# Expert stage of a four-layer tower: two pairs of PSUM banks for the w1 products that run ahead, the gating's SiLU after the second unit, and a lead of eight units

## Chip, cores and metric

One core of one Trainium2 chip runs the whole tower in one launch. The metric is the device time of an execution in microseconds (us). Three runs of the kernel before took 1651.43, 1655.74 and 1656.33 us, so the median is 1655.74 us.

## The reference, cut to what matters

The tower has four sublayers, each added to its input and layer-normalised: a token mixer, a selective scan, a gated mixture of experts, windowed attention, and a routed feed-forward net. The change lies in the mixture of experts:

```python
logits = x @ gate_w + gate_b                      # 16 experts per token
probs = softmax(logits); top_probs, top_idx = top_k(probs, 2)
top_probs = top_probs / sum(top_probs)
dispatch = sum(one_hot(top_idx) * top_probs)      # two non-zero gates per token
h1, h2 = x @ w1[e], x @ w2[e]                     # for all 16 experts, 64 -> 128
hidden = silu(h1) * h2
out = sum over e of dispatch[e] * (hidden @ w3[e])  # 128 -> 64
```

All 16 experts are computed for every token; the gate of an expert that was not chosen is zero.

## The kernel before, in words

Eight batch rows are worked in four pairs; one pair holds two rows of 1024 tokens, one row on partitions 0 to 63 and the other on 64 to 127. A Python loop over the pairs writes out the instruction stream of each engine by hand; nothing is reordered, so each engine's order is the order of the program, and semaphores hold the engines together.

In the expert stage of a pair there are 32 units (`FFN_UNITS`): 16 experts for each of two chunks of 512 tokens. TensorE has four steps for unit j:

- `first(j)` (products at L592): w1 times x into PSUM banks 0 and 1, after the SiLU of unit j-1 (wait at L589).
- `second(j)` (L603): w2 times the gated x into banks 2 and 3, after the `hidden` product of unit j-1.
- `expert_out(j)` (L611): w3 times hidden, accumulated in bank 4 or 5.
- `spread_gate(j)` (L622): the gates of one expert, spread over the 64 partitions of each row into bank 6 or 7.

ScalarE takes the SiLU of banks 0 and 1 for each unit (L898) into a ring of 11 SBUF slots. VectorE multiplies x with the spread gate (L1133, `gate`) and the SiLU with banks 2 and 3 (L1126, `multiply`).

Before the units can be gated, VectorE works out the gates: L1142 to L1154 find the two largest logits, L1155 to L1158 the second choice. For the two gate values it needs one SiLU of the difference of the logits, which ScalarE takes at L901 behind the SiLU of unit `TOP_LATE` = 4. L1161 waits for that, and L1161 to L1170 end the gates (`gates_ready`). TensorE meanwhile runs `first` of the first `LEAD` = 10 units, then waits for `gates_ready`, transposes the gates (L632, eight products into banks 6 and 7), and ScalarE copies them out (L904) behind the SiLU of unit LEAD-1. Then TensorE spreads the gates of units 0 and 1 and enters the loop:

```python
for j in range(FFN_UNITS + 1):
    if j + LEAD < FFN_UNITS: first(j + LEAD)
    if j < FFN_UNITS: second(j)
    if j == NORM_EARLY: norm(1, range(NN // NC))
    if j: expert_out(j - 1)
    if j + 2 < FFN_UNITS: spread_gate(j + 2)
```

So the first 22 turns of the loop hold a `first`, and the later ones do not. In the text "the lead" is the stretch from `first(0)` to the first `spread_gate`. SyncE loads the routed weights of the last sublayer (L327, into `steps`) during the lead; nothing in the expert stage reads or writes `steps`.

Of the kernel before, what the change touches and what calls it, by code (L numbers as in the profile page):

```python
# [11 lines left out]
ACT = mybir.ActivationFunctionType  # L12
# [6 lines left out]
CH = 512  # L19
# [11 lines left out]
FFN_UNITS = NC * NX  # L31
NORM_EARLY = FFN_UNITS - 5
SILU_RING = 11
LEAD = 10
TOP_LATE = 4

UNITS = NC * NT
UNIT_BANK = (0, 2, 6)
# [43 lines left out]
def build_tower(nc, i, out):  # L82
    with ExitStack() as ctx:
        def sb(name, shape, dt=F32):
            return ctx.enter_context(nc.sbuf_tensor(name, shape, dt))

        sem = {n: ctx.enter_context(nc.semaphore(n)) for n in PER}
# [36 lines left out]
        w12 = sb("w12", [P, 2, NX, HID])  # L124
# [33 lines left out]
        h = [even, odd, even, odd, even]  # L158
# [39 lines left out]
        ps = ctx.enter_context(nc.psum_tensor("ps", [P, 8, CH], F32))  # L198

        def banks(k, n=2):  # L200
            return ps[:, k:k + n, :].rearrange("p a b -> p (a b)")
# [41 lines left out]

        def dt_neg(g):
            return sq if g else scratch[:, 2]

        def silu_slot(j):
            k = j % SILU_RING
            tile = scratch[:, 3 + k] if k < 9 else work[:, 3 * (k - 9) * T:(3 * (k - 9) + 1) * T]
            return tile.rearrange("p (g t) -> p g t", g=2)  # L250
# [4 lines left out]
        def x_gated(j):  # L255
            return scratch[:, 2, (j % 2) * CH:(j % 2 + 1) * CH]

        def ffn_in(l, g):
            return scratch[:, 2 * l + g]
# [19 lines left out]
        def at(pair, name, n):  # L279

            return pair * PER[name] + n
# [138 lines left out]
        def _(pe):  # L420
# [8 lines left out]
            for pair in range(PAIRS):  # L429
                mm = pe.matmul  # L430
# [18 lines left out]
                for t in range(NT):  # L449
                    m = mm(ps[:, 6 + t // 4, (t % 4) * P:(t % 4 + 1) * P], xT[:, t * P:(t + 1) * P], wvo_bd[:, :],  # L450
                           start=True, stop=True)
# [19 lines left out]
                for n in range(UNITS):  # L471
                    c, s = divmod(n, NT)
# [4 lines left out]
                    for g in range(2):  # L477
                        half = slice(D * g, D * g + D)
                        m = mm(ps[half, 4 + c, :], vw[:, s, half], scratch[:, n % 4, g * CH:(g + 1) * CH],
                               start=(s == 0), stop=(s == NT - 1))  # L480
# [6 lines left out]
                for c in range(NC):  # L487
                    pe.wait_ge(sem["h0_ready"], at(pair, "h0_ready", c + 1))
                    for lag in range(LAGS):
                        for g in range(2):  # L490
                            half = slice(D * g, D * g + D)
                            m = mm(ps[:, 2 * g + c, :], in_x[half, lag, :],
                                   padded_even[half, PAD + c * CH - lag:PAD + c * CH - lag + CH],
                                   start=(lag == 0), stop=(lag == LAGS - 1))
                    m.then_inc(sem["xin_ps"], 1)
                    for g in range(2):
                        half = slice(D * g, D * g + D)
                        m = mm(ps[:, 4 + 2 * g + c, :], in_z[half, :], h[0][half, c * CH:(c + 1) * CH],
                               start=True, stop=True)
                    m.then_inc(sem["z_ps"], 1)  # L500
                for g in range(2):
# [3 lines left out]
                    for c in range(NC):  # L505
                        m = mm(ps[:, SEL_BANK[g] + c, :], selT[:, :], xc[:, g, c * CH:(c + 1) * CH], start=True, stop=True)
                    m.then_inc(sem["sel_ps"], 1)
                    for c in range(NC):
                        m = mm(ps[:, DT_BANK[g] + c, :], w_dt[:, :], xc[:, g, c * CH:(c + 1) * CH],
                               start=True, stop=True)  # L510
# [67 lines left out]
                for t in range(NT):  # L578
                    pe.wait_ge(sem["h_ready"], at(pair, "h_ready", t * P // NCH + 1))
                    m = mm(ps[:, 6, t * 2 * NX:(t + 1) * 2 * NX], h[1][:, t * P:(t + 1) * P], gate_bd[:, :],  # L580
                           start=True, stop=True)
                m.then_inc(sem["logit_ps"], 1)

                def first(j):

                    c, e = divmod(j, NX)
                    pe.wait_ge(w12_loaded, 16 * 4)
                    if j:
                        pe.wait_ge(sem["silu_ready"], at(pair, "silu_ready", j))  # L589
                    for g in range(2):  # L590
                        half = slice(D * g, D * g + D)
                        m = mm(ps[:, g, :], w12[half, 0, e, :], h[1][half, c * CH:(c + 1) * CH], start=True, stop=True)  # L592
                    m.then_inc(sem["h1_ps"], 1)

                def second(j):

                    e = j % NX
                    pe.wait_ge(sem["x_gated"], at(pair, "x_gated", j + 1))
                    if j:
                        pe.wait_ge(sem["hidden"], at(pair, "hidden", j))  # L600
                    for g in range(2):
                        half = slice(D * g, D * g + D)
                        m = mm(ps[:, 2 + g, :], w12[half, 1, e, :], x_gated(j)[half], start=True, stop=True)  # L603
                    m.then_inc(sem["h2_ps"], 1)
# [21 lines left out]
                for c in range(NC):  # L626
                    mm(ps[:, 4 + c, :], ident, h[1][:, c * CH:(c + 1) * CH], start=True, stop=True)
                for j in range(LEAD):
                    first(j)
                pe.wait_ge(sem["gates_ready"], at(pair, "gates_ready", 1))  # L630
                for t in range(NT):
                    m = mm(ps[:, 6 + t // 4, (t % 4) * P:(t % 4 + 1) * P],  # L632
                           gates4[:, t].rearrange("p r x -> p (r x)"), ident_bf[:, :], start=True, stop=True)
# [4 lines left out]
                for j in range(FFN_UNITS + 1):  # L638
                    if j + LEAD < FFN_UNITS:
                        first(j + LEAD)  # L640
                    if j < FFN_UNITS:
                        second(j)
                    if j == NORM_EARLY:
                        norm(1, range(NN // NC))
                    if j:
                        expert_out(j - 1)
                    if j + 2 < FFN_UNITS:
                        spread_gate(j + 2)
# [61 lines left out]
                for w in range(NW):  # L710
                    for a in range(2):
                        m = mm(ps[D * a:D * a + D, 4 + w // 8, (w % 8) * D:(w % 8 + 1) * D],
                               h[2][:, w * WS:(w + 1) * WS], by_parity[:, :, a, :], start=True, stop=True)
# [22 lines left out]
                for c in range(NC):  # L736
                    pe.wait_ge(sem["h_ready"], at(pair, "h_ready", 2 * NN + NN // NC * (c + 1)))
                    for g in range(2):
                        mm(ps[:, 2 * g + c, :], fiT[:, g, :], h[3][:, c * CH:(c + 1) * CH],
                           start=True, stop=True).then_inc(sem["f_in_ps"], 1)  # L740
                pe.wait_ge(sem["w_routed"], at(pair, "w_routed", PER["w_routed"]))
                for l in range(LAYERS):
                    for c in range(NC):
                        for g in range(2):
# [3 lines left out]
                            for t in range(c * HT, (c + 1) * HT):  # L748
                                m = mm(ps[:, base + c, (t % HT) * P:(t % HT + 1) * P], w_ring[:, l, g, t, 0:HID],  # L749
                                       ffn_in(l, g)[:, t * P:(t + 1) * P], start=True, stop=True)  # L750
# [4 lines left out]
                for c in range(NC):  # L755
                    pe.wait_ge(sem["l1_first"], at(pair, "l1_first", c + 1))
                    pe.wait_ge(sem["l1_second"], at(pair, "l1_second", c + 1))
                    for g in range(2):
                        m = mm(ps[D * g:D * g + D, 4 + c, :], foT, ffn_in(2, g)[:, c * CH:(c + 1) * CH],
                               start=False, stop=True, skip_group_check=True)  # L760
# [5 lines left out]
        def _(act):  # L766
# [15 lines left out]
            for pair in range(PAIRS):  # L782
# [59 lines left out]
                def dt_size(g):  # L842
                    act.activation(dt_neg(g), banks(DT_BANK[g]), ACT.Abs, bias=v("dt_b")).then_inc(sem["dt_read"], 1)

                def exp_dt(g):
                    act.wait_ge(sem["dt_read"], at(pair, "dt_read", g + 1))
                    act.activation(dt_neg(g), dt_neg(g), ACT.Exp, scale=-1.0).then_inc(sem["dt_exp"], 1)

                def log_dt(g):
                    act.wait_ge(sem["dt_exp"], at(pair, "dt_exp", g + 1))  # L850
                    act.activation(dt_neg(g), dt_neg(g), ACT.Ln, bias=v("one")).then_inc(sem["dt_ln"], 1)
# [42 lines left out]
                for j in range(FFN_UNITS):  # L894
                    act.wait_ge(sem["h1_ps"], at(pair, "h1_ps", j + 1))
                    if j >= SILU_RING:
                        act.wait_ge(sem["hidden"], at(pair, "hidden", j - SILU_RING + 1))
                    act.activation(silu_slot(j), ps[:, 0:2, :], ACT.Silu).then_inc(sem["silu_ready"], 1)  # L898
                    if j == TOP_LATE:
                        act.wait_ge(sem["top_diff"], at(pair, "top_diff", 1))  # L900
                        act.activation(g2[:, :], g1[:, :], ACT.Silu).then_inc(sem["top_silu"], 1)  # L901
                    if j == LEAD - 1:
                        act.wait_ge(sem["gatesT_ps"], at(pair, "gatesT_ps", 1))
                        act.activation(gatesT, banks(6), ACT.Copy).then_inc(sem["gatesT_sb"], 1)  # L904
# [51 lines left out]
                for l in range(LAYERS):  # L956
                    name = "l0_ps" if l == 0 else "l1_ps"
                    for c in range(NC):
                        act.wait_ge(sem[name], at(pair, name, 2 * c + 1))
                        for t in range(c * HT, (c + 1) * HT):  # L960
                            m = act.activation(ffn_in(l + 1, 0)[:, t * P:(t + 1) * P],
                                               ps[:, (4 if l == 0 else 0) + c, (t % HT) * P:(t % HT + 1) * P],
                                               ACT.Relu, bias=w_ring[:, l, 0, t, HID:HID + 1])
# [376 lines left out]
```

## Time and profile before

| | |
|---|---|
| profiled execution, device time | 1655.36 us |
| its span, first to last instruction | 1653.6 us |
| mean granted TensorE clock | 0.930 |
| busy TensorE / VectorE / ScalarE / GpSimd | 85% / 65% / 42% / 25% |
| median of three runs | 1655.74 us |

The profile is of one execution. PE is TensorE's products, PEld its weight loads, DVE VectorE, ACT ScalarE, POOL GpSimd, SP SyncE's queue. A float32 product is two instructions, so one `first`, `second` or `expert_out` (two products) shows as four instructions ("x4") and one `spread_gate`, in bfloat16, as two. The granted clock is a share of 2.4 GHz: 1.00 is that level and 0.50 is 1.2 GHz. The four pairs run one after the other; the rows are mostly of the last, whose lead begins at 1436.96 us of the span.

### The profile page before, as it was taken

Reading aid. Unit: us, or ns where it says so; the run is one execution under the profiler, and the core shown is the slowest. Engines: PE = TensorE matmul, PEld = TensorE weight load, DVE = VectorE, ACT = ScalarE, POOL = GpSimd, SP = SyncE. Lnnn points to the kernel's source line nnn. Section 1 sums busy time; section 2 is a strip of 40 time slices with the busy share of each in tenths; the row PEclk is TensorE's granted clock in tenths of the full one; section 3 lists DMA queues with packets and bytes.
Section 4 is the critical chain, followed back from the end, with each engine's and each line's share of the span. In section 5 each row is a group of like instructions: output and inputs, shape, how many; then the busy total and the mean of one; then the engine's idle time right before and its main releaser. Section 6 shows DMA issues by size and latency. Waiting matters only on the chain. (4 is left out here: it accounts for less than half of the span.)

```text
span 1653.6 us, 16757 instructions
## 1 busy us (share of the span) xinstructions
PE 1409.3 (85%) x5750; PEld 572.7 (35%) x5770; DVE 1080.9 (65%) x1253; ACT 691.3 (42%) x979; POOL 415.6 (25%) x242
## 2 busy tenths in 40 slices
PE   6877879988987787998997778799999777789997
PEld 2222223246422222324632223232563222223265
DVE  3599825675559983567465997256746699635673
ACT  0455433234345553324425555332441655433244
POOL 3166600012006650002101764000210276300030
PEclk9989969998999996999898999699989899979998
DMA  8100020000000002000000000100000000010000
GB/s 253 58 0 1 1 64 1 1 1 1 13 0 0 1 1 64 1 1 1 1 13 0 0 1 20 45 1 1 1 1 13 0 0 1 23 29 1 1 1 13
DMA packets 24693, 26.02 MB, mean 16 GB/s; under 512 B 4611, under 2 KB 21795, under 8 KB 24099
## 3 DMA queue, kind: packets, MB, share of 16 engines
q1 hardware_dynamic: 24002, 20.61, 4.3%
q10 hardware_dynamic: 608, 4.34, 0.9%
q8 instruction: 48, 0.79, 0.2%
q14 instruction: 35, 0.28, 0.1%
HBM read 20.73 MB, written 4.21 MB: 15 GB/s over the span
## 5 line engine op out<-in xcount | busy, mean ns | idle before, releaser
L401 POOL TENSOR_TENSOR scratch<-scratch 128x1024 f32<-128x1024 f32 x124 | 306.2, 2470 | 468.4 <-ACT scratch L865 314.6
L1074 DVE TENSOR_TENSOR_SCAN scratch<-ps,scratch 128x1024 f32<-128x1024 f32 x128 | 292.2, 2283 | 5.5 <-ACT ps L858 5.5
L547 PE MATMUL ps<-scratch,consts 128*128 128x512 f32 x512 | 253.4, 617 | 14.0 <-ACT work L889 12.0
L412 POOL TENSOR_TENSOR work<-work,rmax 128x512 f32<-128x512 f32 x64 | 67.5, 1054 | 695.3 <-DVE rmax L1224 695.3
L858 ACT ACTIVATE ps<-steps,vec 128x1024 f32<-128x1024 f32 x128 | 143.1, 1118 | 183.5 <-DVE scratch L1074 183.5
L592 PE MATMUL ps<-h_odd,w 64*128 64x512 f32 x512 | 175.1, 764 | 43.4 <-ACT scratch L898 43.4
L1126 DVE TENSOR_TENSOR scratch<-scratch,ps 128x1024 f32<-128x1024 f32 x108 | 131.8, 1221 | 118.8 <-PE ps L603 113.4
L898 ACT ACTIVATE scratch<-ps 128x1024 f32<-128x1024 f32 x108 | 110.6, 1024 | 228.7 <-PE ps L592 228.7
L1066 DVE TENSOR_TENSOR scratch<-steps,ps 128x1024 f32<-128x1024 f32 x128 | 156.1, 1220 | 23.2 <-PE ps L521 15.0
L521 PE MATMUL ps<-bc,pick 128*128 128x512 bf16 x244 | 78.7, 402 | 98.8 <-DVE scratch L1066 97.4
L603 PE MATMUL ps<-scratch,w 64*128 64x512 f32 x512 | 136.8, 609 | 10.3 <-DVE scratch L1126 10.0
L865 ACT ACTIVATE scratch<-ps 128x1024 f32<-128x1024 f32 x128 | 128.8, 1006 | 27.2 <-PE ps L532 27.2
L611 PE MATMUL ps<-scratch,to_model 128*64 128x512 f32 x512 | 138.1, 618 | 1.4 <-DVE scratch L1126 1.4
L547 PEld LDWEIGHTS ps<-scratch,consts 128*128 128x128 f32 x512 | 90.6, 194 | 118.8 <-issue 76.3
L1133 DVE TENSOR_TENSOR scratch<-h_odd,ps 128x512 f32<-128x512 f32 x128 | 87.6, 687 | 61.2 <-PE ps L622 61.2
L1027 DVE TENSOR_TENSOR scratch<-ps,decayT 128x1024 f32<-128x1024 f32 x64 | 77.1, 1222 | 41.5 <-PE ps L465 29.9
L592 PEld LDWEIGHTS ps<-h_odd,w 64*128 64x128 f32 x512 | 46.2, 216 | 148.1 <-issue 148.1
L532 PE MATMUL ps<-bc,pick 128*128 128x512 bf16 x248 | 80.7, 407 | 17.4 <-ACT scratch L865 13.2
L521 PEld LDWEIGHTS ps<-bc,pick 128*128 128x128 bf16 x256 | 18.0, 98 | 196.7 <-issue 195.3
L603 PEld LDWEIGHTS ps<-scratch,w 64*128 64x128 f32 x512 | 48.1, 191 | 82.5 <-issue 80.5
L688 PE MATMUL ps<-vb,zs 128*128 128x36 f32 x512 | 72.6, 291 | 3.4 <-ACT zs L941 3.4
L666 PE MATMUL ps<-scratch 128*128 128x512 f32 x128 | 69.4, 624 | 5.7 <-ACT scratch L915 5.7
(194 smaller groups left out, 1663.5 us busy)
## 6 DMA issues: line engine op xcount, KB each, us to landing
steps<-routed_table SPq DMA_DIRECT2D x128, 64.5 KB, 1.9
decayT<-in_decayT SPq DMA_DIRECT2D x8, 512.0 KB, 17.3
work<-in_table ACTq DMA_DIRECT2D x1, 2064.0 KB, 13.7
routed_table<-work SPq DMA_DIRECT2D x1, 2064.0 KB, 6.4
w<-in_w ACTq DMA_DIRECT2D x4, 512.0 KB, 21.1
out<-h_even SPq DMA_DIRECT2D x4, 512.0 KB, 2.6
bc<-in_x_next SPq DMA_DIRECT2D x3, 512.0 KB, 3.5
bc<-in_x_first SPq DMA_DIRECT2D x1, 512.0 KB, 3.8
```

The costliest lines, as they stand in the source:

```text
L401: pool.tensor_tensor(hc_slot(k), hs_slot(k), c_slot(k), ALU.mult).then_inc(sem["hc_ready"], 1)
L521: m = mm(ps[:, c, :], pick[:, n:n + 1].to_broadcast([P, P]), bc[:, g, c * CH:(c + 1) * CH], start=True, stop=True)
L547: m = mm(ps[:, 6 + c, :], ident, hc_slot(k)[:, c * CH:(c + 1) * CH], start=(n == 0), stop=(n == NS - 1))
L592: m = mm(ps[:, g, :], w12[half, 0, e, :], h[1][half, c * CH:(c + 1) * CH], start=True, stop=True)
L603: m = mm(ps[:, 2 + g, :], w12[half, 1, e, :], x_gated(j)[half], start=True, stop=True)
L611: m = mm(ps[D * g:D * g + D, 4 + c, :], w3[:, e, :], hidden_slot(j)[:, g, :], start=False, stop=True, skip_group_check=True)
L858: act.activation(banks(DA_BANK), dt[:, k // NS, :], ACT.Exp, scale=v("A", k % NS))\
L865: act.activation(c_slot(k), banks(4), ACT.Copy).then_inc(sem["c_sb"], 1)
L898: act.activation(silu_slot(j), ps[:, 0:2, :], ACT.Silu).then_inc(sem["silu_ready"], 1)
L1066: dve.tensor_tensor(dbu_slot(k), u[:, k // NS, :], banks(0), ALU.mult)\
L1074: dve.tensor_tensor_scan(hs_slot(k), banks(DA_BANK), dbu_slot(k), 0.0, ALU.mult, ALU.add).then_inc(sem["scanned"], 1)
L1126: dve.tensor_tensor(hidden_slot(j), silu_slot(j), ps[:, 2:4, :], ALU.mult).then_inc(sem["hidden"], 1)
```

## The change

`first` puts the products of the units of the lead in two pairs of banks in turn, 0 and 1 for even units, 2 and 3 for odd ones, and in the lead it waits for the SiLU of unit j-2 instead of j-1. Later units use banks 0 and 1 and the old wait. `second(0)` waits for the SiLU of all units of the lead, since banks 2 and 3 are its own. `LEAD` goes from 10 to 8, and the gating's SiLU stands behind the SiLU of unit 1 instead of unit 4.

```diff
-LEAD = 10
-TOP_LATE = 4
+LEAD = 8
+TOP_LATE = 1
+        def first_bank(j):
+            return 2 * (j % 2) if j < LEAD else 0
 # TensorE, first(j)
-                    if j:
-                        pe.wait_ge(sem["silu_ready"], at(pair, "silu_ready", j))
+                    behind = 2 if j < LEAD else 1
+                    if j >= behind:
+                        pe.wait_ge(sem["silu_ready"], at(pair, "silu_ready", j + 1 - behind))
-                        m = mm(ps[:, g, :], w12[half, 0, e, :], ...
+                        m = mm(ps[:, first_bank(j) + g, :], w12[half, 0, e, :], ...
 # TensorE, second(j)
                     if j:
                         pe.wait_ge(sem["hidden"], at(pair, "hidden", j))
+                    else:
+                        pe.wait_ge(sem["silu_ready"], at(pair, "silu_ready", LEAD))
 # ScalarE
-                    act.activation(silu_slot(j), ps[:, 0:2, :], ACT.Silu)
+                    act.activation(silu_slot(j), ps[:, first_bank(j):first_bank(j) + 2, :], ACT.Silu)
```

## Rows read from the trace of the kernel before

**Rows 1.** The page: the chain that ended last, by line; shares of the span.

```profile
PE ps L592 3%; DVE scratch L1074 2%; PE ps L603 2%; PE ps L611 1%; PE ps L688 1%; DVE scratch L1126 1%; PE ps L666 1%; ACT scratch L898 1%; PE ps L676 0%; PE ps L749 0%; DVE scratch L1066 0%; PE ps L622 0%; PE ps L436 0%; PE ps L547 0%; ACT work L803 0%
```

**Rows 2.** Waits over the span: engine, line, waited for; us in total, times, longest.

```profile
PE ps L592 <- ACT scratch L898: 43.4, 36, 1.2
DVE g L1161 <- ACT g L901: 39.9, 4, 11.1
```

**Rows 3.** Timeline, last pair's lead: start, us, engine, line, operation; idle before.

```profile
1436.96 1.13 PE L592 MATMUL ps<-h_odd,w 64*128 64x512 f32 x4
1438.14 1.02 ACT L898 ACTIVATE scratch<-ps 128x1024 f32<-128x1024 f32 x1 [2.89 <-PE ps L592]
1439.31 1.13 PE L592 MATMUL ps<-h_odd,w 64*128 64x512 f32 x4 [1.22 <-ACT scratch L898]
...
1443.97 2.08 PE L592 MATMUL ps<-h_odd,w 64*128 64x512 f32 x4 [1.21 <-ACT scratch L898]
...
1447.26 2.08 PE L592 MATMUL ps<-h_odd,w 64*128 64x512 f32 x4 [1.21 <-ACT scratch L898]
...
1463.67 2.08 PE L592 MATMUL ps<-h_odd,w 64*128 64x512 f32 x4 [1.21 <-ACT scratch L898]
1465.69 1.03 PE L632 MATMUL ps<-ident_bf,gates 128*128 128x128 bf16 x8
1465.79 1.02 ACT L898 ACTIVATE work<-ps 128x1024 f32<-128x1024 f32 x1 [2.26 <-PE ps L592]
1466.76 1.02 ACT L904 ACTIVATE zs<-ps 128x1024 bf16<-128x1024 f32 x1
1467.83 1.07 PE L622 MATMUL ps<-zs,pick 128*64 128x512 bf16 x4 [1.11 <-ACT zs L904]
```

**Rows 4.** Timeline, last pair's gating on DVE, and its SiLU on ACT.

```profile
1439.14 0.17 DVE L1154 TENSOR_SCALAR g<-g 128x16 f32<-128x16 f32 x1
1440.59 0.43 DVE L1158 TENSOR_TENSOR xc<-consts,mo 128x256 f32<-128x256 f32 x1
1449.37 1.02 ACT L898 ACTIVATE scratch<-ps 128x1024 f32<-128x1024 f32 x1 [2.26 <-PE ps L592]
1450.29 0.21 ACT L901 ACTIVATE g<-g 128x16 f32<-128x16 f32 x1
1450.60 0.25 DVE L1161 RECIPROCAL g<-g 128x16 f32<-128x16 f32 x1 [9.58 <-ACT g L901]
1453.80 0.43 DVE L1170 TENSOR_TENSOR gates<-zs,gates 128x256 bf16<-128x256 f32 x1
```

**Rows 5.** Timeline, PE and one ACT row, last pair: first turns of the loop, later ones.

```profile
1468.83 2.08 PE L592 MATMUL ps<-h_odd,w 64*128 64x512 f32 x4
1470.70 1.14 PE L603 MATMUL ps<-scratch,w 64*128 64x512 f32 x4
1475.61 1.13 PE L592 MATMUL ps<-h_odd,w 64*128 64x512 f32 x4
...
1525.89 1.13 PE L592 MATMUL ps<-h_odd,w 64*128 64x512 f32 x4
1526.85 1.02 PE L603 MATMUL ps<-scratch,w 64*128 64x512 f32 x4
1527.07 1.02 ACT L898 ACTIVATE scratch<-ps 128x1024 f32<-128x1024 f32 x1 [2.12 <-PE ps L592]
1527.81 1.08 PE L611 MATMUL ps<-scratch,to_model 128*64 128x512 f32 x4
1528.72 0.39 PE L622 MATMUL ps<-zs,pick 128*64 128x512 bf16 x2
1529.03 1.13 PE L592 MATMUL ps<-h_odd,w 64*128 64x512 f32 x4
...
1538.78 1.13 PE L603 MATMUL ps<-scratch,w 64*128 64x512 f32 x4 [0.25 <-DVE scratch L1126]
1541.37 1.13 PE L603 MATMUL ps<-scratch,w 64*128 64x512 f32 x4 [0.24 <-DVE scratch L1126]
```

**Rows 6.** Windows: stretch, its us, busy by engine, PEclk, DMA share, GB/s.

```profile
1360.00:1365.00 5.00, 3.85 (x11) 1.05 (x10) 4.90 (x4) 3.54 (x4) 3.85 (x2) 1.00 0.00 0
1370.00:1375.00 5.00, 2.81 (x4) 1.29 (x5) 3.42 (x2) 4.08 (x4) 3.81 (x2) 0.69 0.00 0
1437.00:1444.00 7.00, 3.37 (x15) 0.98 (x14) 3.71 (x11) 3.07 (x3) 0.00 (x0) 0.97 0.34 79
631.38:655.23 23.85, 15.51 (x36) 4.48 (x36) 3.31 (x10) 8.24 (x9) 0.00 (x0) 0.50 0.27 64
1444.00:1468.00 24.00, 15.65 (x38) 4.62 (x40) 3.31 (x10) 8.24 (x9) 0.00 (x0) 0.50 0.26 61
```

**Rows 7.** Timeline, PE, last pair's scan stage, around the fall at 1370 us.

```profile
1364.37 0.59 PE L521 MATMUL ps<-bc,pick 128*128 128x512 bf16 x2 [0.51 <-DVE scratch L1066]
1372.19 3.52 PE L547 MATMUL ps<-scratch,consts 128*128 128x512 f32 x4 [3.01 <-ACT work L889]
1376.41 1.88 PE L547 MATMUL ps<-scratch,consts 128*128 128x512 f32 x4
```

More of the change, by code:

```diff
@@ L587, in first @@
                     pe.wait_ge(w12_loaded, 16 * 4)
-                    if j:
-                        pe.wait_ge(sem["silu_ready"], at(pair, "silu_ready", j))
+                    behind = 2 if j < LEAD else 1
+                    if j >= behind:
+                        pe.wait_ge(sem["silu_ready"], at(pair, "silu_ready", j + 1 - behind))
                     for g in range(2):
                         half = slice(D * g, D * g + D)
-                        m = mm(ps[:, g, :], w12[half, 0, e, :], h[1][half, c * CH:(c + 1) * CH], start=True, stop=True)
+                        m = mm(ps[:, first_bank(j) + g, :], w12[half, 0, e, :], h[1][half, c * CH:(c + 1) * CH], start=True, stop=True)
                     m.then_inc(sem["h1_ps"], 1)
@@ L897, in _ @@
                         act.wait_ge(sem["hidden"], at(pair, "hidden", j - SILU_RING + 1))
-                    act.activation(silu_slot(j), ps[:, 0:2, :], ACT.Silu).then_inc(sem["silu_ready"], 1)
+                    act.activation(silu_slot(j), ps[:, first_bank(j):first_bank(j) + 2, :], ACT.Silu).then_inc(sem["silu_ready"], 1)
                     if j == TOP_LATE:
```

## The prediction

> **What bounds the kernel now.** I read the chain of waits first. By line its largest share is the w1 product, 3% of the span [rows 1], about 50 us, in a kernel whose other shares are spread thin. The list of waits says where: those products waited for ScalarE's SiLU 36 times for 43.4 us, nine times in each of four leads, never in the loop; and VectorE waited for the gating's SiLU four times for 39.9 us [rows 2]. So the stretch to look at is the lead, once per pair.
>
> The timeline of the last pair shows its form [rows 3]. There is one pair of banks, so product and SiLU take turns: product from 1436.96, SiLU from 1438.14, next product from 1439.31, 2.34 us per unit. From 1443.97 the same four instructions take 2.08 us instead of 1.13, and a unit 3.28 us (1443.97 to 1447.26). The granted clock was 0.97 over the first 7 us of the lead and 0.50, the 1.2 GHz level, from 1444 to 1468 [rows 6]; before it fell, TensorE had been idle half of each turn. The second pair's lead has 0.50 as well, busy 15.51 of 23.85 us. The lead ends with the first spread at 1467.83: 30.87 us after `first(0)`.
>
> The gates don't bound it. VectorE had L1158 done at 1441.02, stood 9.58 us until ScalarE's small SiLU, started L1161 at 1450.60 and ended L1170 at 1454.23 [rows 4]; TensorE came to the transposes (L632) only at 1465.69, behind ten units. The chain there runs over product and SiLU in turn, ten times.
>
> **The change, part by part** (t counts from `first(0)`, last pair).
>
> *Two pairs of banks.* `first(j)` now waits for the SiLU of unit j-2. The round product, SiLU, product stays 2.34 us but carries two units. TensorE needs 0.96 us per unit (1525.89 to 1526.85, full clock [rows 5]) and ScalarE 0.97 (1465.79 to 1466.76 [rows 3]), both under 1.17, so the round is the limit: `first` 0, 2, 4, 6 start at t = 0, 2.34, 4.68, 7.02 and `first` 1, 3, 5, 7 at 0.96, 3.30, 5.64, 7.98. SiLU 7 starts at 7.98 + 1.18 = 9.16 and the copy of the gates (L904) 0.97 later, at 10.13; the first spread follows 1.07 after the start of the copy (1466.76 to 1467.83 [rows 3]): t = 11.2. Against 30.87 that is 19.7 us less. Bounds, at full clock: below, ScalarE back to back (1.18 + 8 x 0.97 + 0.21 + 1.07 = 10.2); above, TensorE at the low level throughout, 1.87 per unit (1468.83 to 1470.70 [rows 5]): 7 x 1.87 + 2.13 (product to SiLU, 1463.67 to 1465.79 [rows 3]) + 0.97 + 1.07 = 17.3. Which end depends on the clock alone. I take 11.2: TensorE would stream 1.92 of each 2.34 us, and in the scan stage it was busy 3.85 of 5 us with gaps of 0.51 us and was granted 1.00, while it fell to 0.69 where it had stood 3.01 us [rows 6, 7]. The new lead has one gap, from the transposes to the first spread, t = 9.7 to 11.2.
>
> Writing banks 2 and 3 while ScalarE reads 0 and 1 happens before too: L603 from 1526.85, SiLU from 1527.07, 1.02 us as when alone [rows 3, 5]. I cost it at nothing.
>
> *Gating's SiLU after unit 1.* SiLU 1 starts at 1.18 + 0.97 = 2.15 and L901 0.92 later (1449.37 to 1450.29 [rows 4]), t = 3.07. What it needs, L1154, ends at t = 2.35, so ScalarE doesn't stall for it; were it late, SiLU 2 and all behind it would shift by the lateness. L901's 0.21 us falls before SiLU 2 at 3.52: free. L1161 then waits for L1158 (t = 4.06) and not for L901, and the gates are ready 3.63 later (1450.60 to 1454.23), at t = 7.7. This alone shortens nothing in the old lead; here it is the cover that counts: TensorE reaches the transposes at 7.98 + 0.96 = 8.9, so the gates have 1.2 us in hand. At the old place (behind SiLU 4, t near 6.9) they would be ready at about 10.8, and the change would lose some 1.5 us of each lead.
>
> *Transposes.* Eight took 1.03 us at the low level [rows 3]; at the full level no row shows them, so 0.5 (half) to 1.03, ending at t = 9.5 to 10.0. The copy waits for SiLU 7 until 10.13 either way: nothing.
>
> *`second(0)` waits for SiLU 7.* That ends at 10.2, before the copy and the spreads; behind the wait stands the whole of TensorE, but it is met a microsecond before it is asked. Nothing.
>
> *Lead of eight.* The products are the same 32; two go from the lead into the loop. A turn with a `first` lasts 3.14 us (1525.89 to 1529.03), TensorE back to back; one without lasts 2.59 (1538.78 to 1541.37 [rows 5]). Turns 22 and 23 now have one: 2 x 0.55 = 1.1 us more. The ring of 11 slots has more slack with a lead of 8, and the stage's last SiLU comes two turns later but still four turns before turn 27, where its norm is due: nothing.
>
> *First turns of the loop.* Before, they began at the low level: spread at 1467.83, `first` at 1468.83, 1.87 us until `second(0)`, and the third turn's `first` at 1475.61 [rows 3, 5], 7.78 us after the spread. At full clock I lay the same order out: spreads 0.62 (four at 0.31 the pair, 1528.72 to 1529.03), `first` to 1.58, `second(0)` to 2.54, its multiply at 2.75 to 3.97, `second(1)` at 4.1, then `expert_out` and a spread, third turn at 6.3. That is 1.5 us less; between 0 (clock low) and 1.5.
>
> *Other queues.* SyncE's loads are issued as before and run on into the loop; in the lead they moved about 70 GB/s [rows 6] and the SiLU beside them took the same 1.02 us as without. ScalarE's table load comes before unit 0 as before.
>
> **Sum.** Per pair 19.7 + 1.5 - 1.1 = 20.1 us, four pairs 80.3. From the profiled execution's 1655.36 us (span 1653.6 plus 1.8 around it): **1575 us**. The median of the runs, 1655.74, is 0.4 above that execution, which is nothing here.
>
> **A rule weighed.** The Trainium skill, "TensorE: Matmul & The Clock Gate", section "A second HAM failure mode: psum-queue depth-cycling", says that a kernel which cycled through PSUM banks in each iteration idled TensorE briefly between groups of products, so often that the clock swung between its levels and throughput suffered. By that rule the new lead would fall as the old one did, which is the first rival below; the scan stage, with such gaps at 1.00 [rows 6, 7], speaks against it. The same page, section "HAM oscillation — how this bites in real kernels", reports that PSUM double-buffering added no further gain in one kernel (126.6 to 125.5 us). Carried over, the two pairs of banks would win nothing, which is the third rival. Here the trace speaks against that: with the single pair TensorE stands idle 1.2 us in each unit [rows 3].
>
> **Rivals.**
>
> 1. *The clock falls inside the lead all the same*, about 7 us in, as before. Then `first` 6 ends at 9.1, `first` 7 runs 8.9 to 11.0, SiLU 7 from 11.0, spread at 13.05: 1.85 us lost, and the 1.5 us of the first turns too. 4 x 3.35 = 13.4: **1588.5**. For: the old lead fell there in the last pair and the gap before the spread stays. Against: TensorE's share of work per turn goes from about half to over four fifths.
> 2. *The clock is low through the whole lead*: spread at 17.3, saving 13.5 - 1.1 = 12.4 a pair, **1606**. Only a fall ahead of `first(0)` would do it, and the first unit ran at full level [rows 3].
> 3. *The banks don't overlap* (the change doesn't do what it says): the rounds stay, and only the two units fewer count, 2 x 3.28 - 1.1 = 5.5 a pair: **1633**. For: product and SiLU depend on each other. Against: a unit's own dependence is kept and only the neighbour's is cut, and the loop shows L603 and L898 side by side.
> 4. *Slower*: the loop, entered at once after an idle wait, is granted 1.2 GHz. A turn would be 1.87 for each of `first`, `second` and `expert_out` (by the 1.87 above) and 0.5 for the spread, 6.1 us against 3.14, 3.0 lost per turn. From seven low turns in each pair it eats the 20.1 us; all 24 turns give 1655.4 + 4 x (72 - 20.1) = **1863**. Against: entered at 0.50 before, the loop was back at 1.13 us per `first` by its second turn or so, and 1.00 after [rows 5].
>
> **How the numbers follow.** Forecast 0.82; rival 1 0.09, rival 2 0.03, rival 3 0.04, rival 4 0.01; 0.01 for no difference. A result within 0.3% (5 us) can't be told from no change. So faster 0.98, same 0.01, slower 0.01. The forecast's own width: 4 us below (ScalarE bound, 1.0 per pair), 6 above for the first turns; and later stages lose the clock in places (0.69 at 1370 [rows 6]) that will fall otherwise when all moves by 20 us, which I take from the runs' spread of 4.9 us. That gives 1568 to 1584; taking in rival 1, **1568 to 1591**.
>
> **What would show it.** Right: in each lead `first` starts every 1.17 us on average and lasts 1.13, PEclk 1.00; VectorE's wait at L1161 is gone and L1170 ends near t = 7.7; the first spread comes near t = 11.2; turns 22 and 23 take 3.14. Wrong: products of 2.08 us in the lead (rivals 1, 2), `first` still waiting 1.2 us for each SiLU (rival 3), turns of the loop over 3.14 us (rival 4), or the transposes waiting for the gates past t = 9.

## The result, and the profile after

The changed kernel took 1573.51 us, median of four runs (1572.97 to 1579.23), against 1656.03 before (four runs): a ratio of 0.9515, 95% interval 0.9487 to 0.9543. In five more runs of it, beside the experiments below, the ratio was 0.9516 (0.9496 to 0.9537). The forecast was 1575. The profiled execution took 1573.16 us with a span of 1571.4. Below, "the stage" is the expert stage of one pair, from the start of its first w1 product to the start of its last expert product. Line numbers moved by up to 7: L592 is now L597, L898 is L905, L901 is L908, L1161 is L1168, L603 is L610, L611 is L618, L622 is L629, L632 is L639, L904 is L911, L1170 is L1177.

The waits over the span, as in [rows 2]:

```profile
PE ps L597 <- ACT scratch L905: 3.8, 12, 0.4
DVE g L1168 <- ACT g L908: 0.9, 1, 0.9
```

43.4 us of waits for the SiLU have become 3.8, and VectorE's 39.9 us 0.9, all of it in the first pair. The lead of the last pair, as in [rows 3, 4] (adjoining instructions of one line merge, so two units stand in a row "x8" or "x2"):

```profile
1374.51 1.99 PE L597 MATMUL ps<-h_odd,w 64*128 64x512 f32 x8
1375.69 1.94 ACT L905 ACTIVATE scratch<-ps 128x1024 f32<-128x1024 f32 x2 [2.89 <-PE ps L597]
1376.86 2.04 PE L597 MATMUL ps<-h_odd,w 64*128 64x512 f32 x8 [0.36 <-ACT scratch L905]
1377.51 0.22 ACT L908 ACTIVATE g<-g 128x16 f32<-128x16 f32 x1
...
1381.53 2.04 PE L597 MATMUL ps<-h_odd,w 64*128 64x512 f32 x8 [0.29 <-ACT scratch L905]
1381.80 0.43 DVE L1177 TENSOR_TENSOR gates<-zs,gates 128x256 bf16<-128x256 f32 x1
1382.69 1.94 ACT L905 ACTIVATE scratch<-ps 128x1024 f32<-128x1024 f32 x2 [0.40 <-PE ps L597]
1383.50 0.62 PE L639 MATMUL ps<-ident_bf,gates 128*128 128x128 bf16 x8
1384.53 1.02 ACT L911 ACTIVATE zs<-ps 128x1024 bf16<-128x1024 f32 x1
1385.60 0.62 PE L629 MATMUL ps<-zs,pick 128*64 128x512 bf16 x4 [1.48 <-ACT zs L911]
1386.15 1.13 PE L597 MATMUL ps<-h_odd,w 64*128 64x512 f32 x4
...
1391.91 1.13 PE L597 MATMUL ps<-h_odd,w 64*128 64x512 f32 x4
```

A round of 2.34 us (1374.51 to 1376.86) now carries two units, the first spread comes 11.09 us after `first(0)`, and the third turn's w1 product 6.31 us after that. The clock in the first 7 us of this lead and in the rest, as in [rows 6] (stretch, its us, busy by engine, PEclk):

```profile
1374.51:1381.51 7.00, 6.08 (x25) 2.02 (x25) 6.38 (x20) 5.13 (x7) 0.00 (x0) 1.00 0.33 81
1381.51:1385.60 4.09, 2.60 (x16) 1.09 (x16) 0.68 (x2) 3.64 (x4) 0.00 (x0) 1.00 0.35 82
```

TensorE is busy 6.08 of the first 7 us instead of 3.37, and 1.00 is granted to the end of the lead, where the old one had 0.50 from 7 us on.

### The profile page after: what moved, and what is told of

Its sections match the earlier page's. It is cut to its first block and busy times, and to the rows that moved or that the text cites. A ratio compares the mean times of both kernels' runs of the same rounds, so it can differ in the third digit from the quotient of the medians.

```text
span 1571.4 us, 16757 instructions
## 1 busy us (share of the span) xinstructions
PE 1370.2 (87%) x5750; PEld 564.0 (36%) x5770; DVE 1079.3 (69%) x1253; ACT 689.0 (44%) x979; POOL 415.8 (26%) x242
## 5 line engine op out<-in xcount | busy, mean ns | idle before, releaser
L905 ACT ACTIVATE scratch<-ps 128x1024 f32<-128x1024 f32 x108 | 108.8, 1022 | 177.3 <-PE ps L597 177.3
L597 PE MATMUL ps<-h_odd,w 64*128 64x512 f32 x512 | 141.6, 639 | 3.8 <-ACT scratch L905 3.8
L610 PE MATMUL ps<-scratch,w 64*128 64x512 f32 x512 | 134.9, 602 | 8.1 <-DVE scratch L1133 8.1
L618 PE MATMUL ps<-scratch,to_model 128*64 128x512 f32 x512 | 138.1, 618 | 1.4 <-DVE scratch L1133 1.4
L1140 DVE TENSOR_TENSOR scratch<-h_odd,ps 128x512 f32<-128x512 f32 x128 | 87.6, 687 | 20.1 <-PE ps L629 20.1
L610 PEld LDWEIGHTS ps<-scratch,w 64*128 64x128 f32 x512 | 47.4, 186 | 76.6 <-issue 74.7
L483 PE MATMUL ps<-scratch,xc 128*64 128x512 f32 x256 | 69.1, 629 | 3.1 <-DVE scratch L1034 3.1
```

Of the source, the lines that this page charges most:

```text
L597: m = mm(ps[:, first_bank(j) + g, :], w12[half, 0, e, :], h[1][half, c * CH:(c + 1) * CH], start=True, stop=True)
L618: m = mm(ps[D * g:D * g + D, 4 + c, :], w3[:, e, :], hidden_slot(j)[:, g, :], start=False, stop=True, skip_group_check=True)
L905: act.activation(silu_slot(j), ps[:, first_bank(j):first_bank(j) + 2, :], ACT.Silu).then_inc(sem["silu_ready"], 1)
```

## The experiments

The first eight ran on one chip, four beside runs of the kernel before with a median of 1657.39 us and four beside runs with 1657.13; the last ran on another (before: 1656.91). The stage and the whole time are told apart, since the rest of the kernel scatters by more than some of the changes are worth.

| kernel | median us | stage us, four pairs | all the rest, us |
|---|---|---|---|
| before (first profile) | 1656.03 | 129.1, 128.6, 128.7, 128.5 | 1138.7 |
| changed (first profile) | 1573.51 | 109.1, 108.4, 108.4, 108.4 | 1137.1 |
| e1: two pairs of banks only | 1587.93 | 109.7, 109.7, 109.9, 109.7 | 1147.8 |
| e2: lead 8 only | 1635.62 | 123.0, 123.2, 123.6, 121.6 | 1142.6 |
| e3: changed, SiLU behind unit 4 | 1585.69 | 109.8, 111.2, 109.8, 109.8 | 1140.6 |
| e4: before with filler products | 1624.09 | 121.6, 120.9, 121.2, 120.9 | 1145.0 |
| changed, again | 1575.78 | 108.4, 109.0, 108.5, 108.4 | 1142.1 |
| e5: changed, lead 7 | 1578.53 | 108.3, 108.0, 108.0, 108.0 | 1142.0 |
| e6: changed, lead 6 | 1573.43 | 107.9, 109.5, 107.5, 109.5 | 1133.7 |
| e7: changed, gates copied earlier | 1574.97 | 107.9, 108.4, 108.3, 107.9 | 1146.9 |
| e8: before, SiLU behind unit 1 | 1656.72 | 128.6, 130.0, 128.6, 128.5 | 1141.2 |

The stage columns and "the rest" (span less the four stages) are of each kernel's one profile; the medians are over its runs.

**e1, two pairs of banks alone.**

```diff
 # changed kernel
-LEAD = 8
-TOP_LATE = 1
+LEAD = 10
+TOP_LATE = 4
```

> Two pairs of banks with the old lead of 10 and the old place of the gating's SiLU (behind unit 4). My theory (the round of product and SiLU carries two units, TensorE stays at full clock): first 9 starts 10.3 us after first 0, the first spread comes at 13.5 instead of 30.9, the first turns save 1.5, so 18.8 us less per pair, about 1580 us. Rival that the lead's fewer units and the earlier SiLU did the work: near 1656. Rival that two pairs of banks overlap but the clock falls about 7 us in (the lead is longer than eight units): three to four products of 2.08 us per lead, about 1592.

Ratio 0.957 (0.9539 to 0.9601). In the last pair, with `first(0)` at 1389.60:

```profile
1398.95 2.15 PE L597 MATMUL ps<-h_odd,w 64*128 64x512 f32 x8 [0.19 <-ACT scratch L905]
1401.03 0.62 PE L639 MATMUL ps<-ident_bf,gates 128*128 128x128 bf16 x8
1403.13 0.62 PE L629 MATMUL ps<-zs,pick 128*64 128x512 bf16 x4 [1.48 <-ACT zs L911]
```

No product of this lead is slow; the spread comes at 13.53 us and the stage is 109.7, 18.9 less than before: the theory's 18.8. Both rivals fall: in no lead does the clock fall about 7 us in (the third began with its first product at the low clock, hence 109.9). But the whole time is 8 us above what I expected. The excess lies in stages whose code is untouched: in the profiles the rest took 1147.8 us against 1138.7. More on that at the run of the changed kernel.

**e2, a lead of eight alone.**

```diff
 # kernel before
-LEAD = 10
+LEAD = 8
```

> Kernel before with LEAD 8 alone: one pair of banks, SiLU of the gating behind unit 4. My theory: two rounds of 3.28 us go from each lead and 1.1 us come back in the loop, 5.5 us per pair, about 1634 us; products of 2.08 us from the fourth unit on as before. Rival that the wait for the gates bounds the lead: no change, 1656.

Ratio 0.9868 (0.9842 to 0.9895), 21.8 us less: right, with a stage of 123.2 against 128.6 in the second pair and transposes that follow the last w1 product without a wait. The clock fell as before, here in the last pair (where it was back before the spread, hence 121.6):

```profile
1424.35:1431.36 7.01, 3.39 (x13) 0.99 (x13) 2.32 (x7) 3.07 (x3) 0.00 (x0) 0.97 0.32 78
1431.36:1448.66 17.30, 11.36 (x29) 3.42 (x30) 3.31 (x10) 6.18 (x7) 0.00 (x0) 0.52 0.32 77
```

**e3, the gating's SiLU back.**

```diff
 # changed kernel
-TOP_LATE = 1
+TOP_LATE = 4
```

> Changed kernel with the gating's SiLU back behind unit 4. My theory: the gates come ready at 10.7 us after first 0 instead of 7.7, TensorE stands before the transposes from 8.9 on, the first spread comes near 12.5 instead of 11.1: 1.4 us per pair, about 1579 us. Rival that the SiLU's place doesn't matter because ScalarE's last SiLU bounds the lead: 1573.5.

The stage is 109.8 in three pairs against 108.4, the forecast 1.4. The wait is where the theory put it, and the spread comes at 12.50 us (last pair, `first(0)` at 1383.88):

```profile
1394.64 0.62 PE L639 MATMUL ps<-ident_bf,gates 128*128 128x128 bf16 x8 [1.60 <-DVE gates L1177]
1396.38 0.62 PE L629 MATMUL ps<-zs,pick 128*64 128x512 bf16 x4 [1.11 <-ACT zs L911]
```

The second pair lost 1.4 us more: there the first w1 product behind the spread took 1.68 us and w2's 1.92, so the low clock returned after the two idle stretches, which the other three pairs had as well. The whole time (ratio 0.9569, 0.9544 to 0.9594) is 7 us above my 1579, again more than the stage accounts for.

**e4, clock without overlap.**

```diff
 # kernel before, first(j)
                     m.then_inc(sem["h1_ps"], 1)
+                    if j < LEAD:
+                        for g in range(2):
+                            half = slice(D * g, D * g + D)
+                            mm(ps[:, 2 + g, :], w12[half, 0, e, :], h[1][half, c * CH:(c + 1) * CH], start=True, stop=True)
```

> Kernel before (one pair of banks, lead 10, SiLU behind unit 4) with each w1 product of the lead computed a second time into banks 2 and 3, where nothing reads it, while ScalarE takes the SiLU. It splits the gain into clock and overlap. My theory (the clock fell because TensorE stood idle half of each round): PEclk 1.00 in the lead, products of 1.13 us, rounds of 2.34, first spread at 24.3 us, the first turns save 1.5, so 8.1 us per pair, about 1623 us; the other 12 us per pair of the change are overlap. Rival that the alternation of waits, not the idle time, brings the clock down: products of 2.08 us as before and the doubled work on top, 1656 or slower.

Ratio 0.9789 (0.9762 to 0.9816): adding 20 products to each pair took 33 us off the kernel. The lead of the last pair, and its end:

```profile
1423.02:1447.69 24.67, 20.43 (x89) 8.11 (x89) 7.05 (x21) 11.37 (x12) 0.00 (x0) 1.00 0.32 77
```

```profile
1444.04 1.13 PE L592 MATMUL ps<-h_odd,w 64*128 64x512 f32 x4 [0.35 <-ACT scratch L902]
1444.97 1.05 PE L597 MATMUL ps<-h_odd,w 64*128 64x512 f32 x4
1445.20 1.02 ACT L902 ACTIVATE work<-ps 128x1024 f32<-128x1024 f32 x1 [1.31 <-PE ps L592]
1445.96 0.62 PE L636 MATMUL ps<-ident_bf,gates 128*128 128x128 bf16 x8
1446.61 1.02 ACT L908 ACTIVATE zs<-ps 128x1024 bf16<-128x1024 f32 x1 [0.39 <-PE ps L636]
1447.69 0.62 PE L626 MATMUL ps<-zs,pick 128*64 128x512 bf16 x4 [1.11 <-ACT zs L908]
```

L592 is the product that counts, L597 here the filler. The clock stays at 1.00 although TensorE still waits for each SiLU (0.35 us now, 1.21 before): the alternation alone doesn't bring it down, and the idle half did. The spread came at 24.67, not 24.3, since the last filler delays the transposes and these the copy by 0.39. So the clock alone is worth 7.8 us of the stage (128.63 to 120.85, second pair; pairs one and three of e4 began at the low clock), and e4, e1 and the changed kernel give the parts of the change in this order: clock 7.8, overlap 11.1 (120.85 to 109.71), shorter lead with the SiLU moved 1.3 (109.71 to 108.39). In another order the parts would differ: the shorter lead alone, at the low clock, was worth 5.5 (e2).

**The changed kernel again.**

> The changed kernel itself, on the chip of the next three. Expert stage, first w1 product to the last expert product, 108.4 us in each of the four pairs as before. The runs so far show the stages between the expert stages at the low clock for 10 to 23 us per pair with the same code. If that depends on the moment at which each stage meets the clock's falls and rises, the whole time may differ by some us from 1573.5 with the expert stage unchanged; if it belongs to the kernel, low time in those stages is 13.6 us per pair again.

The stage is the same within 0.7 us, and the rest is 1142.1 us against 1137.1: with not one instruction changed, the time outside the stage differs by 5 us, as the first alternative has it. That the moment at which a stage meets the clock's changes decides it is not shown. The stretch from the second pair's stage to the third's lead, first in the first profile, then in this one:

```profile
710.96:988.39 277.43, 236.23 (x980) 107.28 (x985) 202.71 (x226) 134.85 (x202) 98.56 (x53) 0.95 0.01 4
```

```profile
712.13:993.36 281.23, 240.56 (x980) 108.92 (x985) 204.13 (x230) 134.96 (x202) 98.60 (x53) 0.93 0.02 5
```

The stretch is 3.8 us longer: TensorE was busy 4.3 us longer with the same 980 instructions, at a mean clock of 0.93 instead of 0.95. (The 13.6 us of the expectation is the clock lost, 277.4 x (1 - 0.951); the time at the low level is twice that, 27 us in the first profile and 37 in this one.) In the first profile the clock is low in three places of the stretch, and the second and the third stand at waits of TensorE of 4.48 and 3.01 us:

```profile
764.00:776.00 12.00, 9.56 (x45) 8.00 (x46) 1.70 (x7) 3.91 (x11) 0.00 (x0) 0.50 0.00 1
853.00:862.00 9.00, 4.85 (x11) 1.26 (x12) 7.55 (x6) 3.54 (x4) 2.35 (x1) 0.50 0.00 0
924.00:927.00 3.00, 3.00 (x4) 1.28 (x5) 1.27 (x1) 1.87 (x2) 1.83 (x2) 0.50 0.00 0
```

```profile
853.47 1.01 PE L525 MATMUL ps<-bc,pick 128*128 128x512 bf16 x2 [4.48 <-DVE scratch L1073]
923.99 3.51 PE L551 MATMUL ps<-scratch,consts 128*128 128x512 f32 x4 [3.01 <-ACT work L896]
```

In the second profile it is low in the same three, longer in two of them, and in a fourth just before the lead. Over all profiles such stretches between two pairs' stages took from 275.3 us (e6, clock 0.96) to 286.3 (e4, 0.92).

**e5 and e6, shorter leads.**

```diff
 # changed kernel
-LEAD = 8
+LEAD = 7      # e5
+LEAD = 6      # e6
```

> Changed kernel with LEAD 7. My theory: the copy of the gates comes behind SiLU 6, the first spread at 10.2 us instead of 11.1; one more turn of the loop has a w1 product, 0.55 back: expert stage 108.1 us, 1.3 us in all, not measurable in the whole time. Rival that the gates are ready too late for a lead of 7: stage 109 or more.

> Changed kernel with LEAD 6. My theory: now the gates (ready at 7.7 us) bound the lead, transposes from 7.8, first spread at 9.6, 1.5 earlier than with 8; two more turns with a w1 product give 1.1 back: expert stage 108.0 us, TensorE idle 1 us before the transposes behind the last gate instruction of VectorE. Rival that the shorter lead lowers the clock at the first spread (a longer idle stretch): first turns at 2.08 us per w1 product, stage 109.5.

e5: spread at 10.17, stage 108.0, ratio 0.9531 (0.951 to 0.9552): right and not measurable. e6: ratio 0.9505 (0.9482 to 0.9527), and both theories got their pairs. The last pair:

```profile
1378.78 0.62 PE L639 MATMUL ps<-ident_bf,gates 128*128 128x128 bf16 x8 [1.04 <-DVE gates L1177]
1380.51 0.62 PE L629 MATMUL ps<-zs,pick 128*64 128x512 bf16 x4 [1.11 <-ACT zs L911]
1381.06 1.88 PE L597 MATMUL ps<-h_odd,w 64*128 64x512 f32 x4
1382.73 1.92 PE L610 MATMUL ps<-scratch,w 64*128 64x512 f32 x4
```

TensorE waits 1.04 us for the gates and 1.11 for their copy, and then its products are at the low level: stage 109.5. So it went in pairs 2 and 4; pair 1 had the same two gaps and kept full clock (107.9). In pair 3 the lead itself began slower, the wait for the gates was 0.28, and the stage was 107.5. With eight units only the second gap is left, and none of the eight leads in the two profiles of the changed kernel had low products behind it. That the profiled run of e6 was fast, 1569.86 us, comes from the rest (1133.7 us), not from the stage.

**e7, the gates' copy before the last SiLU.**

```diff
 # changed kernel, TensorE
-                for j in range(LEAD):
+                for j in range(LEAD - 1):
                     first(j)
                 ... # wait for the gates, transposes
+                first(LEAD - 1)
 # ScalarE
-                    if j == LEAD - 1:
+                    if j == LEAD - 2:
```

> Changed kernel with the transposes of the gates before the last w1 product of the lead and their copy before the last SiLU. My theory (ScalarE's order bounds the end of the lead, the gates have slack): copy behind SiLU 6, first spread at 10.2 us, no turn added to the loop: expert stage 107.5 us, 0.9 less per pair, 3.5 in all, about 1570. Rival that TensorE is late for the spread because the last w1 product now stands before it: stage 108.4 as before.

Ratio 0.9517 (0.9495 to 0.954), stage 107.9 at best (pairs two and three began at the low clock): half of what I expected. The last pair (`first(0)` at 1383.55):

```profile
1392.65 1.02 ACT L912 ACTIVATE zs<-ps 128x1024 bf16<-128x1024 f32 x1
1393.55 1.03 ACT L906 ACTIVATE scratch<-ps 128x1024 f32<-128x1024 f32 x1
1393.72 0.62 PE L629 MATMUL ps<-zs,pick 128*64 128x512 bf16 x4 [0.42 <-ACT zs L912]
1394.73 1.13 PE L597 MATMUL ps<-h_odd,w 64*128 64x512 f32 x4 [0.39 <-ACT scratch L906]
```

The spread does come at 10.17, 0.92 earlier. But SiLU 7 now runs behind the copy, and the w1 product of unit 8 waits 0.39 for it. Neither theory had that.

**e8, the earlier SiLU alone.**

```diff
 # kernel before
-TOP_LATE = 4
+TOP_LATE = 1
```

> Kernel before with the gating's SiLU moved behind unit 1 and nothing else (one pair of banks, lead of 10). My theory: the gates come ready some 9.6 us earlier, at 7.7 us after the first w1 product, and TensorE still reaches the transposes only behind ten units: first spread at 30.9 us, expert stage 128.6 us, no change of the time beyond the scatter of the other stages (1653 to 1661). Rival that the gating bounds the lead: first spread several us earlier.

Ratio 0.999 (0.9971 to 1.0009). The gates were early and nothing came of it: VectorE, last pair, `first(0)` at 1440.33:

```profile
1448.26 0.43 DVE L1170 TENSOR_TENSOR gates<-zs,gates 128x256 bf16<-128x256 f32 x1
1471.87 1.28 DVE L1133 TENSOR_TENSOR scratch<-h_odd,ps 128x512 f32<-128x512 f32 x2 [23.18 <-PE ps L622]
```

Its wait moved from L1161 to the first spread, 23.18 us instead of 14.29 in the kernel before, and the spread came at 30.86 us as before. (The second pair's lead began at the low clock, hence its 130.0.)

## Why the prediction was right

- *Two pairs of banks.* Right, in mechanism and size: first spread forecast at t = 11.2, measured 11.09 in three pairs (11.79 in the first, whose first products ran at the low clock). e1 shows that this part alone carries 18.9 of the 20.2 us, and e4 that 7.8 of the 18.9 are clock and 11.1 overlap, which the sum had not parted.
- *Gating's SiLU.* Forecast: gates ready at t = 7.7; measured 1382.23 - 1374.51 = 7.72. It is worth nothing alone (e8) and 1.4 with the rest (e3), as the prediction had it.
- *Transposes.* 0.62 us, near the lower bound of 0.5; hidden behind SiLU 7, which ends at 1384.63.
- *Lead of eight and first turns.* The third turn's product came 6.31 us after the spread, against a forecast of 6.3 and 7.78 before. From the spread to the last expert product the last pair took 97.30 us against 97.65: 1.47 won in the first turns, 1.1 given back by the two longer turns, as forecast. The stage went from 128.6 to 108.4, 20.2 against 20.1.
- *Sum.* The four stages give 514.9 - 434.3 = 80.6 us, the forecast 80.3. The span fell by 82.2; the other 1.6 came from the rest, which the change doesn't touch (ahead of the first lead alone it was 1.86, 217.55 to 215.69). That is within the scatter: in the run of the changed kernel again the rest was 5 us longer.
- *Rivals.* 1 and 2 fall by the clock: in none of the eight leads in the two profiles of the changed kernel did it fall (three began with their first products low, which cost at most 0.7 us). 3 falls by e1, 4 by turns of 3.14 us from the third on. Rival 1 was nearer than its numbers: the gap before the spread, which the prediction named, can be followed by the low clock where a second gap stands beside it (one pair of e3, two of e6).
- *The two rules.* Against "A second HAM failure mode: psum-queue depth-cycling" of the Trainium skill's page "TensorE: Matmul & The Clock Gate" this trace decides for this lead: two pairs of banks in turn, with gaps of 0.3 us, kept 1.00. The case without gain from double-buffering on the same page of the Trainium skill ("HAM oscillation — how this bites in real kernels") doesn't carry over: here a second pair of banks gave 18.9 us per pair (e1).
- What the prediction under-rated is the scatter outside the stage. It allowed the runs' spread of 4.9 us; between the profiles here the rest differs by 14 us (1133.7 to 1147.8). That the whole time came out 1.5 us from the forecast is in part luck; the stage, at 0.1 us, is not.

## What to carry to other kernels

Where TensorE and a reader of its banks take turns on one buffer, look for two losses: the turn itself, and the clock that the idle half may cost. Here a second pair of banks won back both (11.1 and 7.8 us per pair), and the shortened stretch then needed its other feeder, the gates, in time (1.4 us in e3). To tell the two losses apart, fill the idle half with products nobody reads: in e4 that alone made the kernel 2% faster. And compare stages in the traces, not only whole times, when a change is worth less than the other stages scatter.

## What the runs showed of the hardware that was not expected

- More work, less time: 80 extra w1 products per launch (20 per pair) made the kernel 33 us faster, since the granted clock stayed at 1.00 instead of 0.50.
- The same instructions between two expert stages took 275.3 to 286.3 us, at mean granted clocks of 0.96 to 0.92; in the profiles before and after they happened to take 277.4 to 277.8 each. Why the low stretches differ in length stays open: no run moved a stage by a set time and nothing else.
- One idle stretch of 1.48 us before the spread left the clock up in eight leads of eight; 1.04 and 1.11 us with only the transposes between were followed by the low clock in two pairs of e6 and not in a third with the same gaps, and 1.59 and 1.11 in one of four in e3. What decides between them is not shown.
